# Edge network of a graph kernel: the scatter of a pair between the second and the third gather group of the next pair

## The edit

The third gather group of pair j+1 is issued behind the scatter of pair j and the small matmul that closes it, no longer ahead of them. Nothing else differs.

```diff
             def edge_step(j, i, k, ahead):
                 if ahead:
-                    for g in range(3):
+                    for g in range(2):
                         gather_rows(j + 1, 1 - k, g)
                 pe.wait_ge(vl_done, j * 2 + 4)
 ...
                 nc.tensor.matmul(ps[:, 4, 480:512], zeros[:, 0:P], zeros[:, 0:32], start=False, stop=False, skip_group_check=True)\
                     .then_inc(row_used[1], 2)
+                if ahead:
+                    gather_rows(j + 1, 1 - k, 2)
```

## The computation

```python
def _L2_gnn_ref(v, e, edge_index, W_enet, b_enet, W_root, bias, gamma, beta):
    src, tgt = (edge_index[0], edge_index[1])
    W_e = (e @ W_enet + b_enet).reshape(-1, in_dim, out_dim)
    msg = jnp.einsum('ei,eio->eo', v[src], W_e)
    agg_sum = jax.ops.segment_sum(msg, tgt, num_segments=N)
    cnt = jax.ops.segment_sum(jnp.ones((msg.shape[0],), v.dtype), tgt, num_segments=N)
    agg = agg_sum / jnp.maximum(cnt, 1.0)[:, None]
    h = agg + v @ W_root + bias
    ...
```

## Where the time went without the edit

| | us |
|---|---|
| time, median of 2 runs (3963.18 to 3967.88) | 3965.53 |
| the profiled execution's own time | 3964.63 |
| its span | 3962.8 |
| edge network's gathers on PE (L868), first and last start in the span | 2400.5 to 2952.9 |

### Profiler output for the unedited kernel

The page is one execution under the profiler, slowest core; times in us unless marked ns, Lnnn a source line. Parts: engine busy times, 40 slices in busy tenths (PEclk is TensorE's granted clock), DMA queues, the critical chain, the costliest instruction groups (busy, mean ns, idle before and its releaser), DMA issues.

```text
span 3962.8 us, 106771 instructions
## 1 busy us (share of the span) xinstructions
PE 3423.9 (86%) x29290; PEld 2892.1 (73%) x29291; DVE 3293.1 (83%) x6445; ACT 2902.1 (73%) x3881; POOL 2815.6 (71%) x2743
## 2 busy tenths in 40 slices
PE   3569999999999699999999996888886888878887
PEld 3448888888888477777777776788885777757776
DVE  6789999999999688888888887888876788768886
ACT  2159999999999599999999984555432567646675
POOL 5557777777777477777777766787754777657774
PEclk9999999999999899999999997887777999989998
DMA  6011111111111321111111111111111222212221
GB/s 82 28 19 24 24 24 24 24 26 24 24 24 24 22 31 29 31 29 31 29 31 29 31 28 28 33 32 32 29 22 27 44 43 43 39 35 44 43 43 30
DMA packets 284087, 125.42 MB, mean 32 GB/s; under 512 B 178942, under 2 KB 258770, under 8 KB 284054
## 3 DMA queue, kind: packets, MB, share of 16 engines
q1 hardware_dynamic: 186838, 89.52, 9.8%
q0 software_dynamic: 83104, 29.07, 7.9%
q10 hardware_dynamic: 14112, 6.43, 0.7%
HBM read 123.01 MB, written 1.78 MB: 31 GB/s over the span
## 4 chain that ended last, share of the span: by engine, by line
PE 33%; POOL 24%; issue 22%; DVE 10%; DMA 4%; DVEq 3%; ACT 3%; ACTq 1%; POOLq 0%; SPq 0%
POOL gb L486 17%; PE ps L813 10%; PE ps L797 10%; POOL gb L476 6%; PE ps L920 4%; PE ps L868 2%; PE ps L803 2%; PE ps L711 2%; DMA eat<-vtab 2%; DMA gb<-table,idx 2%; PE ps L936 1%; ACT rest L676 1%; DVE rest L1074 1%; DVE xt L1185 1%; ACT rest L682 1%
## 5 line engine op out<-in xcount | busy, mean ns | idle before, releaser
L486 POOL DMA_INDIRECT gb<-table,idx x1568 | 1612.5, 1028 | 554.2 <-issue 449.6
L476 POOL DMA_INDIRECT gb<-table,idx x1029 | 1088.4, 1058 | 484.6 <-issue 437.7
L797 PE MATMUL ps<-big,oh 128*128 128x286 f32 (+1 forms) x7840 | 1257.1, 307 | 1.8 <-DVE big L1225 1.8
L797 PEld LDWEIGHTS ps<-big,oh 128*128 128x128 f32 x7840 | 1065.1, 191 | 125.0 <-DVE big L1225 2.3
L813 PE MATMUL ps<-w,ht 128*128 128x320 f32 x3136 | 1009.1, 445 | 108.5 <-DVE xt L1185 106.4
L587 ACT ACTIVATE oh<-iota_f,src_n 128x640 fp32r<-128x640 f32 x1372 | 1024.7, 815 | 0.0
L590 ACT ACTIVATE oh<-oh,ones 128x2560 fp32r<-128x2560 f32 (+1 forms) x392 | 849.3, 2167 | 12.8
L813 PEld LDWEIGHTS ps<-w,ht 128*128 128x128 f32 x3136 | 556.7, 191 | 372.5 <-DVE xt L1185 186.8
L1185 DVE TENSOR_TENSOR xt<-ps,gb 128x640 f32<-128x640 f32 x784 | 643.4, 821 | 80.2 <-PE ps L813 26.6
L1193 DVE TENSOR_REDUCE msg<-xt 128x80 f32<-128x1280 f32 (+1 forms) x392 | 580.9, 1482 | 0.0
L920 PE MATMUL ps<-tabb,oht 128*128 128x240 bf16 x4410 | 516.5, 277 | 46.3 <-DVE mk L1469 28.9
(11 more groups left out here) (228 smaller groups left out, 2898.4 us busy)
## 6 DMA issues: line engine op xcount, KB each, us to landing
gb<-table,idx POOLq DMA_INDIRECT x2597, 2.4
eat<-in_eat SPq DMA_DIRECT2D x196, 192.0 KB, 2.4
eat<-vtab SPq DMA_DIRECT2D x98, 160.0 KB
eat<-vtab SPq DMA_DIRECT2D x49, 288.0 KB
eat<-vtab SPq DMA_DIRECT2D x98, 128.0 KB
rest<-in_edge_attr ACTq DMA_DIRECT2D x98, 64.0 KB, 1.8
idx<-in_src SPq DMA_DIRECT2D x245, 4.0 KB
idx<-in_dst SPq DMA_DIRECT2D x196, 4.0 KB
```

Source lines behind the costliest of these rows:

```text
L476: nc.gpsimd.indirect_dma_start(out=(gb if p == 2 else gr)[:, b, t, 0:tabw[p]], out_offset=None, in_=tabs[p], in_offset=bass.IndirectOffset ...
L486: nc.gpsimd.indirect_dma_start(out=gb[:, b, t, 0:tabw[p]], out_offset=None, in_=tabs[p], in_offset=bass.IndirectOffsetOnAxis(ap=idx[:, b, ...
L797: mm = nc.tensor.matmul(out, oh5[:, b, t, c * P:(c + 1) * P], big[:, b, t, 0:W], start=False, stop=False, skip_group_check=True)
```

## Timing with the edit

Change in run time: +2.8%.

| | before | after |
|---|---|---|
| time, median of 2 runs, us | 3965.53 | 4076.78 (4073.18 to 4080.39) |
| span of the profiled execution, us | 3962.8 | 4071.4 |
| PE's gathers (L868), last start in the span, us | 2952.9 | 3069.0 |

The ratio is 1.0283, 95% interval 1.0258 to 1.0308: slower by 2.8%, some 111 us. All of it lies in the edge network: the span up to 2400 us holds the same busy times in both traces, and the small matmul that closes this stage on PE starts 109 us later (3080.93 us instead of 2971.69). The last gather starts 116 us later, as it now stands behind a scatter.

The account below looks back on a forecast made before the run. The edge network was taken to have no single bound: GpSimd's gathers end last in its first half, PE and DVE alternate in its second. 3965.5 - 24 + 34 = 3975.5 us; predicted 3975 us, range 3945 to 4010.

Parts of the forecast that it names:

- 34 us of new stops of DVE: Edge network: DVE stopped at the third select, 1.0 us in each of 34 pairs, adding 34 us.
- 24 us of waits removed: DVE's 33.8 us of waiting to build a second window's target table: 24 us counted as removed by the earlier scatter.
- The place of the stop: Between DVE's first and third select, 2.99 us must hold half the scatter, the third group and switching: 3.7 us.
- a sum of 0.7 us: DVE's stop before the third select at PE's faster rate: 0.98, 2.2 and about 0.5 us against 2.99 us.
- over 2 us at the slower rate, where PE mostly bounded the pair already: DVE's stop before the third select with PE slow: over 2 us, in pairs said to be mostly bound by PE already.
- The absorption: At the other 15 pairs, the new stop was to vanish in DVE's wait for GpSimd's gathers, adding nothing.
- The stated way to the other side: PE stays at the slower rate, all 49 pairs stop 2.1 us, nothing gained: about 4068 us; slower had chance 0.06.

## Looking back

### Why the prediction was wrong

It gave 3975 us, 3945 to 4010, from 34 us of new stops of DVE less 24 us of waits removed. The measured time is 4076.78 us. The main cause: behind the scatter, the third gather group closed a ring of waits between PE and DVE (scatter, third group, third select, values, target tables, scatter of the next pair), and PE's work on that ring ran far below the full clock: the third group at a mean granted 0.56, where it stood at 0.98 before, and the first scatter of a pair at 0.75, where it stood at 0.99. DVE's selects now wait 145.3 us for PE, where they waited 2.7. In a kernel whose third select reads the bank of the second group, so that it does not wait for the third, and whose source tables are built at the end of the pair, the ratio to the kernel before was 1.0035 instead of 1.0283. With PE's wait ahead of each scatter filled with 22 wide matmuls, the clock of the stage rose from 0.75 to 0.91 and the ratio was 1.0087.

- **The place of the stop was right.** The prediction said that the second half of the scatter and the third group must fit between DVE's first and third select, 2.99 us, and would not. That is where DVE stopped.
- **Its size is the step that failed**: "I take 1.0 us for each of 34 pairs". The stop was 142.6/48 = 2.97 us, at all 48 pairs whose group was moved (1.8 to 3.9 us). The 1.0 us stood near a sum of 0.7 us with every piece at the full clock. At that clock even 0.7 was enough: with the wait filled, the third select waited 0.3 us in the mean in the 27 pairs whose third group ran at full clock. Unfilled, the third group took 3.66 us in the mean instead of 2.2, and the scatter ahead of it was slowed too. In one pair the two took 4.02 us at a granted 0.50 and 3.23 us at 0.57, and the third select came 6.65 us behind the first.
- **The reason for discounting the slower rate was wrong**: "over 2 us at the slower rate, where PE mostly bounded the pair already". In the old order PE's work at the slower rate was mainly groups 0 and 1 (a mean granted 0.71) and the scatter of a second window, and no select waited for it beyond 2.7 us in all; the third group stood at 0.98 and the scatter of the first window at 0.99. In the new order it is the other way round: PE waits for the target tables in each pair, mostly 2.3 to 2.75 us, and it is the third group, for which DVE waits, that falls to 0.56, while groups 0 and 1, after which PE idles, stand at 0.96. The prediction took the clock for a property of the stage; it was one of the place in the ring.
- **The gain was over-estimated.** DVE's wait for the scatter ahead of a target table fell from 41.3 to 24.5 us, 16.8 us instead of the 24 counted.
- **The absorption was there, but spared no pair.** The prediction left 15 pairs without a stop, as they wait for GpSimd's gathers anyway. That wait did fall, from 33.2 to 6.9 us, so 26.3 us of the new stops replaced it. But every pair was stopped.
- **The stated way to the other side is what happened**: all pairs stopped at the slower rate, 2.1 us each, 4068 us. Slower by over 2% was given a chance of 0.06. That its sum came within 9 us of the measured time is in part luck: the real stop was longer, 2.97 us, and 43 us came back in the other two waits, which it put at nothing.

How much is order and how much is clock: 40 narrow matmuls of zeros in PE's wait left the clock at 0.75 and the ratio at 1.0278; 22 wide ones of real data raised the clock to 0.91 and brought it to 1.0087. So at least some 1.9 of the 2.8 points, about 76 us, needed the lower clock. It had its effect through the ring: freed of the wait, the kernel lost 0.35% in all, although the third group still stood at 0.68 in the mean. Of what is left with the wide filling, most is clock again: 51 of the 58 us for which the selects still waited lie in the 21 pairs whose third group was still slow. The order alone, at 0.3 us a pair, would come to some 14 us over 48 pairs (an estimate from the other 27, in some of which a wait for GpSimd's gathers hides part of it).

The Trainium skill's page "TensorE: Matmul & The Clock Gate", section "HAM oscillation — how this bites in real kernels", describes a loop in which each wait of PE, there for DMA, makes the next burst start at half rate, every time round. The trace agrees that the fall comes back in every turn (the third group at 0.50 to 0.67 in all 48 pairs), but not that the burst starts so: 11 of the 48 first scatters behind such a wait still stood at the full clock. The same page, section "Wait — 56ns, not 53.3ns?", puts back-to-back matmuls at columns over 1.2 GHz when cold, and columns over 2.4 GHz plus some 2.5 ns when warm. For the 80 columns here that is, as an estimate from the page, 66.7 and 35.8 ns; the traces show 4.02/60 = 67.0 ns at a granted 0.50 and 5.00/135 = 37.0 ns at 1.00.

### What to carry to other kernels

Before moving work behind something else in an engine's program, follow what waits for it round the loop. Work that only a buffer bound loosely can end in a ring with the next iteration, and then what does not fit into the slack there is paid in every turn. Where the trace shows PE at two rates, ask which part of its work stands at which, and whether the new order makes PE wait where it did not: here the third group went from a granted 0.98 to 0.56 while the mean of the stage only went from 0.80 to 0.75. Price both rates for what will be waited for, and do not take the mean or the best row. A cheap test of such a theory is to take the dependence away in the data, or to move half of the work: here half the group cost 0.5% and the whole 2.8%.

### What the runs showed of the hardware that had not been expected

In one pair of the changed kernel, with one window, a wait of 2.7 us ahead of the scatter was followed by half clock for most of the 7.25 us of scatter and third group (granted 0.57 and 0.50), although PE had worked at 1.00 up to that wait. The clock fell not in the wait itself, which still shows 1.00, but during the scatter behind it. Shorter waits went both ways: in the kernel before, the scatter of a first window, mostly behind a wait of some 0.8 us, stood at 0.99 in the mean, while in a pair with two windows the second scatter, behind a further wait of 0.95 us, ran at 0.50. Work that computes nothing of use made the kernel faster: 22 matmuls of 240 columns per pair, 118.9 us of PE in sum, took the ratio from 1.0283 to 1.0087, while 40 of 32 columns of zeros, with 1.49 us of the wait left open behind them, changed neither the clock nor the time. Whether width, data or the open wait made the difference was not separated.
